# Adapter gathers moved behind the last expert's row gathers, and five bfloat16 products of ones added ahead of the first expert's rows

**Profiler page.** The page is one execution under the profiler, slowest core; times in us unless marked ns, Lnnn a source line. Parts: engine busy times, 40 slices in busy tenths (PEclk is TensorE's granted clock), DMA queues, the critical chain, the costliest instruction groups (busy, mean ns, idle before and its releaser), DMA issues.

```text
span 231.9 us, 4094 instructions
## 1 busy us (share of the span) xinstructions
PE 181.3 (78%) x1128; PEld 142.7 (62%) x1128; DVE 140.4 (61%) x604; ACT 113.6 (49%) x313; POOL 126.3 (54%) x140
## 2 busy tenths in 40 slices
PE   7885999999788876899798798995045777777970
PEld 2674999998686765678367377664033544544750
DVE  4684588889887894178445515441035566779771
ACT  2469788786434695433532523543013444445730
POOL 5232005555566467778778778000678888885230
PEclk9999799999999998899999999999555799999999
DMA  6949992000000001112331322111121111221011
GB/s 209 294 92 342 301 294 89 23 23 25 17 30 27 25 0 48 46 45 79 90 93 38 98 76 60 57 45 47 34 57 45 45 43 36 71 59 45 23 48 45
DMA packets 19768, 18.35 MB, mean 79 GB/s; under 512 B 2544, under 2 KB 16166, under 8 KB 19622
## 3 DMA queue, kind: packets, MB, share of 16 engines
q1 hardware_dynamic: 17370, 13.40, 19.3%
q0 software_dynamic: 2368, 4.73, 7.6%
q10 hardware_dynamic: 12, 0.00, 0.0%
HBM read 13.93 MB, written 4.19 MB: 78 GB/s over the span
## 4 chain that ended last, share of the span: by engine, by line
POOL 45%; issue 20%; PE 16%; DVE 8%; DMA 4%; ACT 4%; DVEq 2%; SPq 0%; POOLq 0%; ACTq 0%
POOL xr_g L552 12%; POOL y_all L575 12%; POOL xh_g L534 6%; POOL a_rows L564 5%; PE bank L1073 5%; POOL rstd L582 3%; PE bank L1063 3%; PE bank L843 3%; POOL h_g L542 2%; POOL rstd L528 2%; DMA expert_rows_in<-xh_g 2%; POOL x_all L523 2%; PE bank L924 1%; DMA xr_g<-expert_rows_in,row_of 1%; DMA expert_rows_out<-y_g 1%
## 5 line engine op out<-in xcount | busy, mean ns | idle before, releaser
L575 POOL DMA_INDIRECT y_all<-expert_rows_out,from_slot x32 | 30.8, 962 | 27.0 <-DMA expert_rows_out<-y_g 18.3
L552 POOL DMA_INDIRECT xr_g<-expert_rows_in,row_of x32 | 34.6, 1082 | 11.6 <-issue 9.1
L743 ACT ACTIVATE h_g<-bank,cols 128x512 f32<-128x512 f32 x32 | 21.7, 687 | 30.9 <-PE bank L1063 30.1
L1073 PE MATMUL bank<-w_all,h_g 128*128 (+1 forms) x256 | 29.9, 275 | 0.0
L1073 PEld LDWEIGHTS bank<-w_all,h_g 128*128 128x128 f32 x256 | 29.3, 192 | 0.5 <-issue 0.5
L1063 PE MATMUL bank<-xrT_g,w_g 128*128 128x512 f32 x56 | 25.2, 592 | 0.0
L528 POOL TENSOR_TENSOR rstd<-ve,cst 128x2 f32<-128x2 f32 x8 | 5.7, 716 | 29.8 <-DVE ve L1344 29.8
L1510 DVE SCALAR_TENSOR_TENSOR x_all<-y_all,gate,x_all 128x128 f32<-128x128 f32 x32 | 10.2, 348 | 15.9 <-DMA y_all<-expert_rows_out,from_slot 15.3
L582 POOL TENSOR_TENSOR rstd<-ve,cst 128x2 f32<-128x2 f32 (+2 forms) x13 | 12.8, 986 | 9.9 <-DVE ve L1564 7.0
L1424 DVE COPY w_g<-w_all 128x512 f32<-128x512 f32 x8 | 3.8, 480 | 22.5 <-PE bank L1063 15.2
L1063 PEld LDWEIGHTS bank<-xrT_g,w_g 128*128 128x128 f32 x56 | 10.1, 190 | 10.0 <-issue 9.8
(11 more groups left out here) (254 smaller groups left out, 510.5 us busy)
## 6 DMA issues: line engine op xcount, KB each, us to landing
w_all<-in_L_ffn_w SPq DMA_DIRECT2D x1, 2048.0 KB, 9.4
expert_rows_out<-y_g SPq DMA_DIRECT2D x8, 256.0 KB, 2.3
mask_i<-in_mask_Bx1xS_ik SPq DMA_DIRECT2D x1, 1024.0 KB, 7.2
expert_rows_in<-xh_g SPq DMA_DIRECT2D x8, 128.0 KB, 1.8
out<-fin_g SPq DMA_DIRECT2D x8, 128.0 KB, 1.8
ctx_all<-in_ctx SPq DMA_DIRECT2D x1, 768.0 KB, 7.7
cst<-in_constants SPq DMA_DIRECT2D x1, 640.0 KB, 4.7
x_all<-in_x SPq DMA_DIRECT2D x2, 256.0 KB, 3.6
```

The lines of the kernel that those rows point to most:

```text
L552: pool.indirect_dma_start(out=xr_g[:, e % 2, c, :], out_offset=None, in_=xbuf, in_offset=bass.IndirectOffsetOnAxis(ap=row_of[:, e * SC + c ...
L575: pool.indirect_dma_start(out=y_all[:, t, k, :], out_offset=None, in_=ybuf, in_offset=bass.IndirectOffsetOnAxis(ap=from_slot[:, k, t:t + 1 ...
L743: act.activation(h_g[:, c, :], bank[1 + c][:, :], ACT.Gelu, bias=cols36[:, bass.ds(HC * e + c, 1)]).then_inc(s_gelu, 1)
L1073: last = pe.matmul(bank[6][:, s * D:(s + 1) * D], h_g[:, c, s * P:(s + 1) * P], w2_all[:, bass.ds(e, 1), c, :].rearrange("p a d -> p (a d) ...
```

**Old kernel.**

| what | value |
|---|---|
| time, median of 3 | 232.75 us (232.43 to 233.05) |
| profiled execution, its own time | 234.04 us |
| profiled execution, span | 231.9 us |
| TensorE busy / VectorE / ScalarE / GpSimd | 181.3 / 140.4 / 113.6 / 126.3 us |
| mean granted TensorE clock | 0.939 |
| row gathers (L552), 32 | 34.6 us, mean 1082 ns |
| adapter gathers (L564), 8 | 11.3 us, mean 1414 ns |
| chain that ended last: GpSimd L552 / L564 | 12% / 5% of the span |

**Computes.**

```python
def _L0_ffn_ref(x, wg, w1, b1, w2, b2):
    ...
    disp = jnp.zeros((E, cap, D), x.dtype).at[e_flat, p_flat].add(x_rep * kmask[:, None])
    h = jax.nn.gelu(jnp.einsum('ecd,edh->ech', disp, w1) + b1[:, None, :], approximate=False)
    y = jnp.einsum('ech,ehd->ecd', h, w2) + b2[:, None, :]
    yk = y[e_flat, p_flat]
    ...

def _L1_ffn_ref(x, W, b, ids, weights):
    Wsel = W[ids]            # 8 of 32 matrices of 128x128
    bsel = b[ids]
    out = jnp.einsum('k,kod,bsd->bso', weights, Wsel, x)
    out = out + jnp.einsum('k,ko->o', weights, bsel)
    return out
```

**Patch.** The adapter gathers leave the loop over the experts and are issued behind the last expert's row gathers; VectorE sums the adapter rows in expert 7's side work instead of expert 6's. Ahead of the first expert's rows TensorE makes five products of a 128x128 tile of bfloat16 ones with 512 columns of ones into bank 0, which the turning of the first rows overwrites.

```diff
--- before.py
+++ after.py
@@ -43,6 +43,7 @@
 ACT_FROM, POOL_FROM = 19, 27
 STEP = CAP + P
 TO_P = 1.5 * 2.0 ** 23 * P
+BRIDGE = 5
 WARM_UP = 19
 HALF = CAP // 2
 AHEAD = 5
@@ -559,13 +560,11 @@
                     pool.indirect_dma_start(out=b_sel[0:PICKS, :], out_offset=None, in_=bA,
                                             in_offset=bass.IndirectOffsetOnAxis(ap=ids_c[:], axis=0)
                                             ).then_inc(s_abg, 16)
-                if 2 <= e < 6:
-                    for i in range(2 * (e - 2), 2 * (e - 2) + 2):
-                        pool.indirect_dma_start(out=a_rows[:, i, :], out_offset=None,
-                                                in_=WA.rearrange("a o d -> (a o) d"),
-                                                in_offset=bass.IndirectOffsetOnAxis(ap=a_idx[:, i:i + 1], axis=0)
-                                                ).then_inc(s_ag, 16)
-
+
+            for i in range(PICKS):
+                pool.indirect_dma_start(out=a_rows[:, i, :], out_offset=None, in_=WA.rearrange("a o d -> (a o) d"),
+                                        in_offset=bass.IndirectOffsetOnAxis(ap=a_idx[:, i:i + 1], axis=0)
+                                        ).then_inc(s_ag, 16)
 
             pool.wait_ge(s_vec_in, 16)
             pool.wait_ge(s_y_out, 16 * EXPERTS)
@@ -1076,6 +1075,9 @@
                 last.then_inc(s_f2, 1)
 
             pe.wait_ge(s_kv_act, 4)
+            for i in range(BRIDGE):
+                pe.matmul(bank[0][:, :].rearrange("p (a b) -> p a b", b=P), ones16[:],
+                          ones16[:].unsqueeze(1).to_broadcast([P, 4, P]), start=True, stop=True)
             first_half_turned(0)
             pe.wait_ge(s_kv_act, 5)
             pe.wait_ge(s_kv_dve, 3)
@@ -1471,7 +1473,7 @@
                     v.wait_ge(s_vec_in, 16)
                     v.tensor_tensor(vw_all[:, :, 1, :], vw_all[:, :, 0, :],
                                     g0_b[:].unsqueeze(1).to_broadcast([P, TILES, D]), ALU.mult).then_inc(s_masked, 1)
-                if e == 6:
+                if e == 7:
                     v.wait_ge(s_ag, 16 * PICKS)
                     v.tensor_scalar(a_sum[:], a_rows[:, 0, :], w_b[:, 0:1], None, ALU.mult)
                     for i in range(1, PICKS):
```

**Predicted.** Eight experts, with TensorE and GpSimd taking turns as the limit; without adapter gathers there, TensorE's 7.48 us period should hold. 232.75 - 5.7 = 227.1 us, products counted as nothing; range 225.7 to 229.3 us, faster 93%.

**Effect.** Change in run time: -2.6%.

| what | before | after |
|---|---|---|
| time, median of 4 | 232.9 us (232.43 to 234.04) | 227.4 us (226.59 to 231.56) |
| ratio after to before | | 0.9744, 95% interval 0.9695 to 0.9794 |
| traced execution, its own time / span | 234.04 / 231.9 us | 231.56 / 229.4 us |
| TensorE busy / VectorE / ScalarE / GpSimd | 181.3 / 140.4 / 113.6 / 126.3 us | 182.9 / 140.5 / 113.2 / 127.7 us |
| mean granted TensorE clock | 0.939 | 0.926 |

The kernel is faster by 2.6%.

A forecast was written before the change was run, and what follows sets the result against it.

The forecast's parts named there:

- TensorE would keep its own period from the third expert on: Expert loop: with adapter gathers gone, TensorE turns each next expert's rows every 7.48 us, without waiting for GpSimd.
- The 5.7 us forecast as saved: Expert loop: five periods from 105.08 us end at 142.5 instead of 148.15 us, and all that follows moves along.
- GpSimd would need about 6.7 us for an expert's four row gathers: Expert loop: four row gathers at 1.25 us take 5.0 us, about 6.7 us where one is stretched.
- the adapter gathers would run from 134 to 146 us, and the sum end 1 us ahead of the last expert's products: Behind the last row gathers: gathers land near 148.5 us; VectorE's sum ends near 152.7, the products at about 153.7.
- the products would bring nothing: Before the first rows: five products fill 1.1 us of idle, may halve the 3.53 us half layer; gain counted as nothing.
- a fall of the clock on the first expert's second layer: Rival: TensorE at half clock there and in the next first layer, 7 us more, giving 234.1 us; slower 3%.

The follow-up runs named there:

- the kernel's second trace: The kernel after, run once more with no edit on the chip of three other follow-up kernels, for another trace: 227.19 us, ratio 0.974 to the kernel before.

**Why the prediction was right.**

The main cause of the measured gain is that GpSimd no longer spends its own time on eight adapter gathers while it feeds rows to the experts. With the move alone and no products the kernel took 227.02 us, against 233.55 before on the same chip; in the traces the way from the turning of expert 1's rows to that of expert 7's fell from 50.55 to 44.70 us, and the rest of the kernel stayed. That it is GpSimd's time and not the adapter rows' transfers was shown by filling the place of the gathers with arithmetic on GpSimd that moves nothing: 53.01 us for that way, and 237.04 us for the kernel against 233.71 before on the same chip. With one adapter gather behind each expert's rows, instead of all at the end, the same way took 47.51 us and the kernel 229.29 us.

The prediction, 227.1 us against a measured 227.4, step by step:

- That TensorE would keep its own period from the third expert on: right. It was taken as 7.48 us, and 7.45 us was measured for each of the five experts, with no wait for rows. The 5.7 us forecast as saved were 5.84 in one trace of the kernel after and 5.85 in another, the first from expert 2's rows on and the second from expert 1's.
- That GpSimd would need about 6.7 us for an expert's four row gathers: the size was loose. In one trace of the kernel after it was 5.1 to 7.3 us from one expert's first gather to the next one's, since in one expert two gathers are stretched, to 1.55 and 2.59 us. All are below TensorE's 7.45 us, the widest by only 0.2, and nothing came of it.
- That the adapter gathers would run from 134 to 146 us, and the sum end 1 us ahead of the last expert's products: right, 133.8 to 145.0 us in the kernel's second trace, and VectorE was idle for 1.5 us behind the sum in both. This margin was the thin point. In the kernel with filler, where the gathers came later, the same sum ended too late and the last expert's bias add slipped by 1.24 us.
- That the products would bring nothing, because the second expert's rows land when they land: right. With the products alone the kernel took 232.57 us against 233.55 before, a ratio over the single executions of 0.9986 (0.994 to 1.0033), and from the first row gather to the turning of expert 1's rows all traces have 11.4 to 11.8 us, whether the first half layer took 1.97 or 3.53 us. That the products are what makes this half layer fast is not shown: without them, and with the gathers moved, it took 1.96 us too, behind a fall of the clock that came earlier.
- That a fall of the clock on the first expert's second layer was the strongest danger: it was seen, but much smaller than the 7 us it was priced at. One of the kernel's two traces has it, that of the execution of 231.56 us, behind 2.07 us of idle time; the layer took 5.37 us instead of 3.74, and 1.63 us were lost, not two whole layers at half speed. The clock was back after about 3.5 us. The step at fault is to have taken the fall to last as long as both layers. Whether the products make this fall likelier there is open: it was seen in one trace of the six that have the products and in neither of the two that don't, and five more products in the idle time brought no gain in the median (227.87 against 227.19 us).

**What to carry to other kernels.**

Where two engines alternate as the limit of a loop, compare their own sums of time for one round: work taken off the slower one gains only until the other's period is reached, here 5.85 of the 13.75 us that the eight gathers held GpSimd for in the trace before, from the start of each pair to that of the next row gather. Work with a late consumer belongs behind the last urgent issue of a queue, and the margin of that consumer has to be counted, because a shared in-order engine passes its lateness on. Filler products in an engine's idle time gain nothing where its next wait is for a transfer: with five of them the time was 0.9986 (0.994 to 1.0033) of that without. And a fall of the clock costs only where that engine is the limit: 1.63 us on one second layer where TensorE set the pace, nothing on another where it waited for rows anyway.

**What the runs showed of the hardware.**

An indirect gather of 128 rows keeps GpSimd busy for 0.94 us and takes 1.25 us from start to start, of adapter or token rows alike. Beside an operation of VectorE on 128x2048 float32 with two inputs (2.3 us) it was busy for up to 3.0 us, and beside one with one input (1.23 us) for 1.4 to 1.7 us. Moving the adapter gathers behind the last row gathers did not take these delays away: they fell on the row gathers instead, whose mean rose from 1082 to 1200 ns while that of the adapter gathers fell from 1414 to 1126. GpSimd's arithmetic is hit too: three 128x128 operations took 2.36 us alone and 4.5 to 4.8 us beside such an operation.

In six of the eight traces TensorE's granted clock falls to 0.50 somewhere between 84 and 104 us, for some 3 to 3.5 us, at a place that differs between executions of one kernel: from about 85 to 88.5 us in one trace of the kernel after, from 100 to 103.5 us in the other, and from 91 to 94 us in the trace before. One of the six, that with the filler on GpSimd, has a second fall, from 124 to 127.5 us. The Trainium skill says in TensorE: Matmul & The Clock Gate, section What's actually happening, that the gate's own rhythm does not start with the kernel, so that one kernel shows different counts of slow products; this agrees. Where it falls decides what it costs: nothing that shows on the keys and values or on the first half layer, 1.63 us on the first expert's second layer when TensorE set the pace, and nothing on a later second layer of the same 5.37 us when TensorE was waiting for rows.
